# The second pair's linear attention moved from the drain into the middle of the local-attention layers

**Profile.** How to read it: one execution, slowest core, us unless ns; L and a number is a source line. 1 busy time by engine, 2 the same in 40 slices (tenths; PEclk the granted TensorE clock), 3 DMA queues, 4 the chain that set the end, 5 groups by cost and what they waited for, 6 DMA issues and landing times. The chain is left out here.

```text
span 692.2 us, 13705 instructions
## 1 busy us (share of the span) xinstructions
PE 596.4 (86%) x5096; PEld 451.9 (65%) x5096; DVE 457.8 (66%) x928; ACT 378.7 (55%) x690; POOL 381.1 (55%) x250
## 2 busy tenths in 40 slices
PE   3548888996998788679999999999999999997867
PEld 3347777886897546456776657667666666575654
DVE  5845586163398513798898976789857889673253
ACT  4225755467655134267776665666737667545231
POOL 4483037001773664579999854887836897460010
PEclk9958999999999779899999999999999999999999
DMA  9945358566694100001111100001101001011001
GB/s 281 304 129 165 108 163 248 161 181 203 174 260 126 42 27 9 9 16 33 32 25 25 33 16 16 18 16 34 32 1 33 17 18 32 16 25 40 1 0 31
DMA packets 41148, 53.62 MB, mean 77 GB/s; under 512 B 5061, under 2 KB 29434, under 8 KB 41082
## 3 DMA queue, kind: packets, MB, share of 16 engines
q1 hardware_dynamic: 39034, 48.54, 25.1%
q0 software_dynamic: 2048, 4.20, 1.9%
HBM read 36.09 MB, written 9.18 MB: 65 GB/s over the span
## 5 line engine op out<-in xcount | busy, mean ns | idle before, releaser
L1504 PE MATMUL ps<-cst,arena 128*128 128x128 f32 x782 | 121.2, 287 | 53.1 <-DVE arena L1198 10.5
L1504 PEld LDWEIGHTS ps<-cst,arena 128*128 128x128 f32 x782 | 91.7, 146 | 83.9 <-issue 36.4
L825 POOL TENSOR_TENSOR rn<-ssq,cst 128x16 f32<-128x16 f32 x32 | 94.8, 2964 | 61.3 <-DVE ssq L1346 60.0
L832 POOL TENSOR_TENSOR arena<-arena,rn 128x1024 f32<-128x1024 f32 x32 | 72.2, 2258 | 33.7 <-DVE arena L1337 31.0
L819 POOL TENSOR_TENSOR arena<-arena,tabs 128x512 f32<-128x512 f32 x64 | 88.2, 1398 | 3.3 <-ACT arena L920 3.3
L785 POOL TENSOR_TENSOR arena<-arena 128x1152 f32<-128x1152 f32 x16 | 34.7, 2193 | 81.3 <-DVE arena L1198 49.8
L1681 PE MATMUL ps<-wqkv,arena 128*128 128x512 f32 x128 | 62.6, 612 | 4.9 <-ACT arena L908 2.6
L1328 DVE TENSOR_TENSOR arena<-arena,tabs 128x1024 f32<-128x1024 f32 x32 | 45.1, 1411 | 27.4 <-ACT arena L920 27.3
L920 ACT ACTIVATE arena<-ps 128x1024 f32<-128x1024 f32 x32 | 32.8, 1025 | 53.8 <-PE ps L1681 53.6
L990 ACT ACTIVATE arena<-ps,arena 128x128 f32<-128x128 f32 x184 | 52.3, 369 | 9.9 <-PE ps L1649 9.5
L1657 PE MATMUL ps<-arena 128*128 128x128 f32 x368 | 51.2, 284 | 2.6 <-ACT arena L996 2.4
(11 more groups left out here) (190 smaller groups left out, 1294.6 us busy)
## 6 DMA issues: line engine op xcount, KB each, us to landing
arena<-in_pack SPq DMA_DIRECT2D x46, 515.0 KB, 3.9
arena<-arena SPq DMA_DIRECT2D x56, 130.0 KB, 2.3
slot_rows<-arena SPq DMA_DIRECT2D x2, 1472.0 KB, 11.5
arena<-slot_rows SPq DMA_DIRECT2D x46, 64.0 KB
out_rows<-arena SPq DMA_DIRECT2D x46, 64.0 KB, 3.6
wqkv<-in_L_ffn_wqkv SPq DMA_DIRECT2D x1, 1536.0 KB
x<-in_x SPq DMA_DIRECT2D x4, 256.0 KB, 4.6
out<-x SPq DMA_DIRECT2D x4, 256.0 KB, 2.6
```

The lines of the kernel that those rows point to most:

```text
L825: g.tensor_tensor(rn[:, b % 2], ssq[:, b % 2], mhalf, ALU.pow).then_inc(rn_ready, 1)
L832: g.tensor_tensor(qk, qk, bc(rn[:, b % 2], 2, D1), ALU.mult).then_inc(rotated, 1)
L1504: return nc.tensor.transpose(dst, src, ident)
```

**Old kernel.**

| | before |
| --- | --- |
| time, median of 3 runs | 692.07 us (691.81 to 693.94) |
| the profiled execution's own time | 694.0 us |
| its span in the trace | 692.2 us |
| busy share: TensorE, VectorE, ScalarE, GpSimd | 86%, 66%, 55%, 55% |
| TensorE busy, 350 to 600 us | 240.4 of 250 us |
| TensorE busy, 620 to 692.2 us | 54.3 of 72.2 us |
| granted TensorE clock, whole span | 0.954 |
| granted clock, 350 to 660 us | 1.00 in each stretch |
| granted clock, 660 to 670 us | 0.83 |

**Task.**

```python
def _L1_attn_ref(x, Wq, bq, Wk, bk, Wv, bv, Wo, bo, R):     # 16 heads of 8
    q = split_heads(x @ Wq.T + bq)
    k = split_heads(x @ Wk.T + bk)
    v = split_heads(x @ Wv.T + bv)
    q_prime = _feature_map(q, R)       # exp(x R - |x|^2 / 2), x over sqrt(8)
    k_prime = _feature_map(k, R)
    kv = jnp.einsum('bhnd,bhne->bhde', k_prime, v)
    z = 1.0 / (jnp.sum(q_prime, axis=-1) + 1e-08)
    out = jnp.einsum('bhnd,bhde,bhn->bhne', q_prime, kv, z)
    ...
    return out @ Wo.T + bo
...
xn = _layernorm(x, axis=-1)
x = x + _L1_attn_ref(xn, ...) + _L1_ffn_ref(xn, ...)
```

**Change tried.** Pair 1's six linear stages move from steps 33 to 36 to steps 17 to 28, with one stage of one batch in each step and two steps between the stages of a batch, still at the end of the step. Their start (the headmask copy on GpSimd) is in step 16, and the bias additions on GpSimd move from steps 32 and 33 to 18 and 19. The buffers move from the layers' rotation buffers to the space that the experts' weights and gathers had (`MOE + 4096`), with the small `kve` apart, so the wait for the last tile's keys is gone; in its place ScalarE waits for block 0's combination (`combined`), which is long past. `STAGED`, where the transposed probabilities lie, moves by 64 columns.

```diff
--- before.py
+++ after.py
@@ -298,9 +298,13 @@
                 else:
                     at_step(s + 4, "late", "final", p * U + u)
     for b in second:
-        at_step(L * TILES + b - U, "late", "l1_bias", b)
+        at_step(2 * U * T + 2 + b - U, "late", "l1_bias", b)
     at_step(U * T, "late", "hid_ones", 0)
-    linear(1, L * TILES + 1, 2, "late")
+    s = 2 * U * T + 1
+    at_step(s - 1, "late", "l1_start", 1)
+    for j, name in enumerate(LINEAR):
+        for u in range(U):
+            at_step(s + U * j + u, "late", name, U + u)
     for s in range(L * TILES + LAST + 4):
         for engine, operations in STEPS.items():
             for name, behind in operations + (("late", 0),):
@@ -436,14 +440,15 @@
         n_tiles, first_tile, first_slot, end_tile = (arena[:, at_route + 464 + 8 * i:at_route + 472 + 8 * i] for i in range(4))
         ended = arena[0:1, at_route + 496:at_route + 496 + PAIR_TILES * E]
         n_ended = arena[0:1, at_route + 680:at_route + 680 + PAIR_TILES]
-        STAGED = at_route + 704
-
+        STAGED = at_route + 768
 
 
         FRONT, V_AT = 6144, 13312
-        a2_parts = [("qs", 512), ("ks", 512), ("sqq", 512), ("sqk", 512), ("vt", 512), ("kve", HV)]
-        a2 = [carve(0, U, a2_parts), carve(FRONT, U, a2_parts)]
-        for of_pair in a2:
+        a2_parts = [("qs", 512), ("ks", 512), ("sqq", 512), ("sqk", 512), ("vt", 512)]
+        a2 = [carve(0, U, a2_parts), carve(MOE + 4096, U, a2_parts)]
+        assert MOE + 4096 + U * 2560 <= STAGED
+        for of_pair, at_kve in zip(a2, (U * 2560, STAGED + 2240)):
+            of_pair["kve"] = slots(at_kve, U, HV)
             for name, place in (("qp", "sqq"), ("kp", "sqk"), ("o1", "qs"), ("o1T", "ks")):
                 of_pair[name] = of_pair[place]
 
@@ -871,9 +876,6 @@
                                 g.memset(v_own(u, t).rearrange("p (h d) -> p h d", h=H1)[:, :, D1:DV], 1.0)
                             g.memset(vb[:, u], 0.0).then_inc(v_marked, 1)
                     if name == "l1_start":
-                        if i:
-
-                            pool.wait_ge(k_transposed, L * TILES)
                         for u in range(U):
                             g.tensor_copy(l1buf("kve", i * U + u)[:, P:HV], headmask).then_inc(kve_marked, 1)
                     if name == "hid_ones":
@@ -1027,7 +1029,7 @@
                             act.wait_ge(proj_done, B)
                         if i == U:
 
-                            act.wait_ge(k_transposed, L * TILES)
+                            act.wait_ge(combined, B)
                         for c, (dst, bank) in enumerate((("qs", LQ), ("ks", LK))):
                             act.wait_ge(l1_qkv, 3 * i + c + 1)
                             for to, function in ((dst, ACT.Identity), ("sqq" if c == 0 else "sqk", ACT.Square)):
```

**After the run.** Run time went up by 0.8%.

The changed kernel took 699.79 us, median of 4 runs (698.14 to 702.69), against 691.94 us before (691.35 to 693.94). The ratio is 1.008 with a 95% interval of 1.0046 to 1.0115; timed once more in ten runs it was 1.0068 (1.0043 to 1.0093). The two medians are 7.9 us apart, and 5.9 when timed once more; by the ratios the kernel is slower by about 5 us, where 4 us less was forecast.

A forecast was written before the change was run, and what follows sets the result against it. The prediction took TensorE to bound the steps where the stages go, and program order the drain. Its terms, 20 - 25 + 1.5, gave about 4 us less: 688.0 us, range 682.5 to 694.5.

The forecast's parts named there:

- TensorE sets the pace in the middle: Where the stages go, TensorE was said to be the limit: busy 9.67 of 10 us at full clock, VectorE 8.80.
- About 19.6 us of products for the pair: TensorE's work for the moved stages: about 9.8 us for one batch, 19.6 for the pair, the same at either place.
- Gaps filled and fresh waits cancel, so the middle grows by 20: Middle: 1 to 2 us off for gaps filled, about 2 on for fresh waits for banks 3, 6 and 7.
- The last hidden products start 25 us earlier: Drain: the last tile goes straight on, needing about 15 us from 630.60, so these products start near 646, not 671.40.
- The low clock costs 1.5 us: End of the drain: TensorE idles about half of that stretch, its clock may stay low into the last hidden products; 1.5 us charged.
- The rival that the prediction named: Middle: each of twelve steps waits another 0.7 us on VectorE, GpSimd or a bank, ending near 696 us; slower had chance 0.16.

**Why the prediction was wrong.**

**The cause.** The stages were moved from a place where they cost 20.8 us to one where they cost 25.8. "The middle" is here the stretch from the scores of step 17 to those of step 33, where the stages now lie, and "the drain" the rest up to the end, where they lay. With the stages left out the kernel took 0.9698 of the time before, and its trace gives both prices: its middle was as long as that of the kernel before (180.58 us in both, against 206.41 with the stages in it), its drain 20.8 us shorter (46.15 against 66.94). The 5 us between the two prices are the 0.7 to 0.8% by which the changed kernel is slower. In the middle 5.20 of the 25.83 us are new idle time of TensorE, which waits at the stages mainly for PSUM banks 6 and 7 that VectorE's normalisation of an earlier tile still has to read (5.9 us in six waits). With the stages two microseconds later in TensorE's order, behind the next query and key products, those waits were gone, the middle cost 16.3 us and the kernel took 0.994 of the time before. So neither the middle of the layers as such nor the buffers (the new buffers with the old steps took 0.9996 of the time) made it slower, but the end of the step as the place.

**"TensorE sets the pace in the middle."** Right. All of the stages' products came on top: TensorE's busy time there rose by 20.6 us at a clock of 1.00.

**"About 19.6 us of products for the pair."** Right in size: the same instructions add 18.1 us of busy time with the stages behind the next query and key products, and 20.6 at the end of the step, where each of the added waits also lengthens the busy time around it.

**"Gaps filled and fresh waits cancel, so the middle grows by 20."** This is the step that failed, and in it the term of the fresh waits. It took 1 to 2 us off for filled gaps, and 1.7 were filled. It put about 2 us on for fresh waits for banks 3, 6 and 7, and they were 6.9: 5.9 for banks 6 and 7, and 1.0 for bank 3, which ScalarE had still to read. That left 5.2 us of new idle time, and with 20.6 us busy the middle grew by 25.8. The trace of the kernel before had what was needed. At the end of step 17 the last products of TensorE end near 451.6 us (they start at 450.48 and take 1.13), while VectorE is still at work on the sums of squares and reads banks 6 and 7 only afterwards:

```profile
450.25 1.21 DVE L1344 TENSOR_REDUCE ssq<-arena 128x16 f32<-128x1024 f32 x1
...
451.81 0.69 DVE L1365 TENSOR_TENSOR arena<-ps,rsi 128x512 f32<-128x512 f32 x1
```

Nothing of TensorE waited for that read before, since the next products for these banks, the weighted values of the next tile, start at 457.04 us. A stage put at the end of the step has to wait for the end of that read, here at 452.50 us. In the changed kernel TensorE was idle for 1.15 us at this point, and went on 0.26 us after the read had ended. Asking how busy VectorE was on average (8.8 of 10 us) did not show this; asking when it reads the bank does.

**"The last hidden products start 25 us earlier."** The mechanism was right: the last tile went straight on. Counted from the last scores the start came 23.1 us earlier, as the chain from the last tile's ready probabilities took 17.7 us and not 15. What the sum by durations left out is VectorE's program order, on its timeline in the changed kernel:

```profile
666.93 0.42 DVE L1471 COPY arena<-ps 128x256 f32<-128x256 f32 x1
668.15 1.12 DVE L1113 TENSOR_SCALAR arena<-arena,mv,rstd 128x128 f32<-128x128 f32 x4 [0.80 <-POOL rstd L773]
669.18 0.86 DVE L1099 BATCH_NORM_STATS2 stats<-arena 128x6 f32<-128x128 f32 x4
```

The last batch's shifted rows are there at 667.35, but its statistics (L1099) stand behind the other batch's normalisation (L1113), which waits for GpSimd's inverse deviation: 1.8 us, until 669.18. Another 0.4 us is the low clock over the last transposes.

**"The low clock costs 1.5 us."** Right in kind and somewhat small. In one trace of the changed kernel two groups of hidden products ran at half clock, in the other three; with constant products added to keep TensorE busy ahead of them none did, and the drain was 2.1 and 3.0 us shorter than in these. The Trainium skill, TensorE: Matmul & The Clock Gate, "The HAM clock gate (the "warmup" mystery)", says that activity is what releases the throttle and that how many products run slow varies from run to run; both traces and the run with added products agree.

**The sum.** Forecast was 20 - 25 + 1.5, 4 us less. By the two traces it is +25.8 - 23.1 + 1.6, and 0.2 less ahead of the middle: 4.1 us more. The terms that missed are the growth of the middle, 5.8 us too small, and the gain in the drain, 1.9 us too large. The rival that the prediction named, another 0.7 us of waiting on an engine or a bank in each of the twelve steps (8.4 us) and 696 us, had the right mechanism: seven of the twelve stages (six for each of two batches) waited for a bank, 6.9 us in all. It lands near the measured loss partly by luck, since it has too much waiting in the middle and too large a gain in the drain. It was given too little weight: slower had a chance of 0.16, and the range ended at 694.5 us.

**What to carry to other kernels.**

Moving work into a stretch where its engine is the limit costs about its full busy time there, plus fresh waits, less the gaps that it fills (here 25.8 us at the end of the steps and 16.3 two microseconds later); the move pays only if that is less than what the work costs at its old place (here 20.8 us). One run that leaves the work out measures both prices. Inside a pipelined step the place counts as much as the step: before putting products at a point of TensorE's order, look up in the trace when the last reader of their PSUM banks is done at that point, and put them behind independent products that cover the difference. The Trainium skill, PSUM — Partial Sum Buffer, "Summary: rules for kernel authors", has reads guarded by semaphore per bank and matmuls aimed at a different bank; this case shows the price of the guard where the bank is shared, 5.9 us in six waits.

**What the runs showed of the hardware.**

A wait of TensorE cost more than its idle time. The changed kernel's middle has 20 waits and 192.72 us of busy time; with the stages put behind the next query and key products the same instructions have 9 waits and 190.14 us. The idle time fell by 6.93 us and the stretch by 9.5. At one wait that both traces allow to compare, TensorE was idle for 1.15 us and lost 1.39: unstopped, the group ahead of it overlaps the next by 0.17 us, and the group behind it is 0.07 us faster. The ends of the groups are modelled in the profile, but their starts show the same loss.

The clock fell within pauses of under 3 us. In the changed kernel it went to 0.50 within a pause of 2.98 us that followed one of 2.50, as the windows of its drain show:

```profile
668.00:670.00 2.00, 0.66 (x4) 0.42 (x4) 1.85 (x8) 0.00 (x0) 0.11 (x1) 1.00 0.00 0
670.00:672.00 2.00, 0.00 (x0) 0.00 (x0) 0.81 (x7) 0.78 (x1) 1.01 (x1) 0.58 0.00 0
672.00:674.00 2.00, 1.05 (x5) 1.05 (x6) 0.90 (x4) 0.00 (x0) 0.00 (x0) 0.50 0.00 0
```

With the stages left out it had fallen already behind pauses of 0.38 to 0.69 us, after one of 1.10:

```profile
639.84 2.07 PE L1765 MATMUL ps<-wo,arena 128*128 128x128 f32 x8 [0.69 <-ACT arena L957]
```

There the projection took 2.07 us in place of 1.16. The changed kernel has the same products with the same pauses in its drain, and there the same projection took 1.16 us at full clock. So the same pauses left the clock at full speed in one execution and were followed by half speed in another.
